# A routed mixture-of-experts block on one core: shared down projection moved behind the expert loop, one-hots laid out by rank, rounding moved to DVE, PSUM home of the slot table changed

## What was changed

The rounding of the context is done by DVE alone, first half and then second half. Units u0 to u4 stay in the routing; u5 is placed on PE behind places, on ACT behind the first rows_high and on POOL behind the first six gathers. All of shared_down is placed behind the expert loop on PE, and all eight sums (vector_out) are done by DVE in the loop over chunks at the end. shared_out and add_chunk are gone. oh_j is laid out with the rank outside, so that the product for one rank reads 135 adjacent columns; ACT reads oh_s by stride to make it. oh_p keeps its layout. The slot table is accumulated in bank 6 in place of bank 0, and each chunk's 8 products wait for that chunk alone. The eighth home of the loads of planes is early_c in place of s_int.

```diff
-        oh_j = oh_j_f[:, :].bitcast(fp16).rearrange("p (c j k) -> p c j k", c=C, k=TOPK)
+        oh_j = oh_j_f[:, :].bitcast(fp16).rearrange("p (c k j) -> p c k j", c=C, k=TOPK)
-        homes = [(early, 3), (xc, 2), (oh_j_f, 2), (s_int_f, 1)]
+        homes = [(early, 3), (xc, 2), (oh_j_f, 2), (early_c, 1)]
-        SHARED = ["u0", "u1", "u2", "d0", "u3", "d1", "u4", "d2", "u5", "d3", "d4", "d5", "d6", "d7"]
-        ONE_HOTS_AT = {"u3": [0], "d1": [1, 2], "u4": [3, 4], "d2": [5, 6], "u5": [7]}
+        ONE_HOTS_AFTER = {3: range(0, 3), 4: range(3, C)}
...
             for r in range(R):
                 sp.wait_ge(y_st[r], quads * 16 + 16)
+            sp.wait_ge(sh_int, 2 * NS)
+            sp.wait_ge(glo_ok, quads * R + 3)
...
-            pool.wait_ge(cv_ok, C * KB)
-            pool.wait_ge(cm_ok, 1)
-            pool.tensor_tensor(cv[:, 0:HALF_C], cv[:, 0:HALF_C], cm[:, 0:HALF_C], ALU.add).then_inc(cq_ok, 1)
-            pool.wait_ge(cq_ok, 1)
-            pool.tensor_tensor(cq_flat[:, 0:HALF_C], cv[:, 0:HALF_C], cm[:, 0:HALF_C], ALU.subtract).then_inc(cq_ok, 1)
...
+            for u in range(2 * NS - 1):
+                shared_product(u)
             for r in range(R):
                 pool.wait_ge(gidx_ok, r + 1)
                 gather(pool, r)
             for f in range(2):
                 pool.wait_ge(gidx_ok, R + f + 1)
                 gather(pool, f)
+            shared_product(2 * NS - 1)
...
-                    act.activation(oh_j[:, c, :, :], oh_s[:, c, :, :], ACT.Copy,
+                    act.activation(oh_j[:, c, :, :], oh_s[:, c, :, :].rearrange("p j k -> p k j"), ACT.Copy,
                                    scale=token1[:, c:c + 1]).then_inc(ohj_ok, 1)
...
             for f in range(2):
                 act.wait_ge(rT_ps, f + 1)
                 rows_high(act, f)
+            shared_gate(act, 2 * NS - 1)
...
-            step(v.tensor_tensor(cv[:, HALF_C:], cv[:, HALF_C:], cm[:, HALF_C:], ALU.add))
-            settle()
-            v.tensor_tensor(cq_flat[:, HALF_C:], cv[:, HALF_C:], cm[:, HALF_C:], ALU.subtract).then_inc(cq2_ok, 1)
+            for h in range(2):
+                es = slice(h * HALF_C, (h + 1) * HALF_C)
+                step(v.tensor_tensor(cv[:, es], cv[:, es], cm[:, es], ALU.add))
+                settle()
+                v.tensor_tensor(cq_flat[:, es], cv[:, es], cm[:, es], ALU.subtract).then_inc(cq_ok, 1)
...
-            for c in range(HC, C):
-                vector_out(v, c)
-                if c < HC + 2:
-                    weights_low(v, number(v, first_nths[c - HC]), c - HC, c - HC + 1)
+            for f in range(2):
+                weights_low(v, number(v, first_nths[f]), f, f + 1)
...
-            v.wait_ge(sh_fin, HC)
-            v.wait_ge(sh_fin_v, HC)
             for c in range(C):
+                vector_out(v, c)
                 v.wait_ge(back_in[c], 16)
...
+                v.wait_ge(sh_fin_v, c + 1)
                 v.tensor_tensor(fin[:, c, :], fin[:, c, :], back[c][:, 0, :], ALU.add).then_inc(y_sum, 1)
...
-                if c >= HC + 2:
-                    pe.wait_ge(sh_fin_v, c - HC - 1)
-                elif c >= 2:
-                    pe.wait_ge(sh_outc, c - 1)
+                if c >= 2:
+                    pe.wait_ge(sh_fin_v, c - 1)
...
-            def places():
-
-                pe.wait_ge(cw_ok, 2)
-                for n in range(C * 8):
-                    c = n // 8
-                    if n % 8 == 0:
-                        pe.wait_ge(ohj_ok, c + 1)
-                        pe.wait_ge(ohp_ok, c + 1)
-                    ins = pe.matmul(bank[0][:, 0:COLS], oh_p[:, c, :, n % 8], oh_j[:, c, :, n % 8], start=(n == 0), stop=(n == C * 8 - 1))
-                ins.then_inc(tab_ps, 1)
+            def places(c):
+
+                pe.wait_ge(ohj_ok, c + 1)
+                pe.wait_ge(ohp_ok, c + 1)
+                for k in range(TOPK):
+                    ins = pe.matmul(bank[6][:, 0:COLS], oh_p[:, c, :, k], oh_j[:, c, k, :],
+                                    start=(c == 0 and k == 0), stop=(c == C - 1 and k == TOPK - 1))
+                if c == C - 1:
+                    ins.then_inc(tab_ps, 1)
...
-            between = {"u2": [counts], "d0": [cumulate], "u3": [slot_experts, ranks], "d3": [places]}
-            for what in SHARED[1:]:
-                (shared_gate_up if what[0] == "u" else shared_down)(int(what[1]))
-                for routing in between.get(what, []):
-                    routing()
+            for u in range(1, NS):
+                shared_gate_up(u)
+            counts()
+            cumulate()
+            shared_gate_up(NS)
+            slot_experts()
+            ranks()
+            shared_gate_up(NS + 1)
+            for c in range(C):
+                places(c)
+            shared_gate_up(NS + 2)
...
             gate_up(0)
+            pe.wait_ge(sh_act, 2 * NS)
+            pe.wait_ge(sh_up, 2 * NS)
...
             loop_over_quads(pe, quads, quad)
+
+            pe.wait_ge(cw_ok, 2)
+            pe.wait_ge(y_ok, quads * R)
+            for c in range(C):
+                shared_down(c)
```

More of the change, by code:

```diff
@@ L176, in xattn_moe_kernel @@
         s_int = sb("s_int", [P, 2 * NS, TH])
-        s_out = sb("s_out", [P, 2, H])
         fin = x1
@@ L195, in xattn_moe_kernel @@
         RANKS = TOPK * H
-        s_int_f = s_int[:, :, :].rearrange("p u t -> p (u t)")
-        homes = [(early, 3), (xc, 2), (oh_j_f, 2), (s_int_f, 1)]
+        homes = [(early, 3), (xc, 2), (oh_j_f, 2), (early_c, 1)]
         back = [home[:, n * RANKS:(n + 1) * RANKS].rearrange("p (k h) -> p k h", k=TOPK) for home, count in homes for n in range(count)]
@@ L204, in xattn_moe_kernel @@
         ld_c, ld_gate, ld_bias, ld_sh = (sem(n) for n in ("ld_c", "ld_gate", "ld_bias", "ld_sh"))
-        cqs_ok, dqq_ok, qs_ok, qv_ok, cq2_ok = (sem(n) for n in ("cqs_ok", "dqq_ok", "qs_ok", "qv_ok", "cq2_ok"))
+        cqs_ok, dqq_ok, qs_ok, qv_ok = (sem(n) for n in ("cqs_ok", "dqq_ok", "qs_ok", "qv_ok"))
         made = sem("made")
@@ L217, in xattn_moe_kernel @@
         sh_fin_v = sem("sh_fin_v")
-        sh_gu, sh_act, sh_up, sh_int, sh_out, sh_outc, sh_fin = (
-            sem(n) for n in ("sh_gu", "sh_act", "sh_up", "sh_int", "sh_out", "sh_outc", "sh_fin"))
+        sh_gu, sh_act, sh_up, sh_int, sh_out = (sem(n) for n in ("sh_gu", "sh_act", "sh_up", "sh_int", "sh_out"))
         row_in = [sem(f"row_in{r}") for r in range(R)]
@@ L281, in gather @@
                 bounds_check=T + R * P - 1, oob_is_err=True).then_inc(row_in[r], 16)
-        def add_chunk(pool, c):
-            pool.wait_ge(sh_outc, c + 1)
-            pool.tensor_tensor(fin[:, c, :], s_out[:, c % 2, :], x1[:, c, :], ALU.add).then_inc(sh_fin, 1)
         def vector_out(v, c):
@@ L289, in vector_out @@
             v.tensor_tensor(fin[:, c, :], OB[c % 2][:, 0:H], x1[:, c, :], ALU.add).then_inc(sh_fin_v, 1)
[L291 to L295, removed]
         def rows_high(act, b):
@@ L481, in _, with shared_product @@
                 pool.tensor_tensor(att[:, ATT_BUFFER[c], :], att[:, ATT_BUFFER[c], :], x_sb[:, c, :], ALU.add).then_inc(tx_ok, 1)
[L483 to L491, removed]
+            def shared_product(u):
+                pool.wait_ge(sh_act, u + 1)
+                pool.wait_ge(sh_up, u + 1)
+                w = SW[u % NS]
+                pool.tensor_tensor(s_int[0:w, u, :], s_silu[0:w, u % 2, :], s_up[0:w, u % 2, :], ALU.mult).then_inc(sh_int, 1)
+            for u in range(2 * NS - 1):
+                shared_product(u)
             for r in range(R):
@@ L568, in _ @@
                     "p (c e) -> p c e", c=HC), ACT.Sigmoid).then_inc(score_ok, 1)
[L570 to L575, removed]
+            for u in range(2 * NS - 1):
+                shared_gate(act, u)
+                if u == NS:
                     for h in range(2):
@@ L578, in _ @@
                         act.activation(maskT[:, h * TH:(h + 1) * TH], bank[0][0:E, 0:TH], ACT.Copy).then_inc(maskT_ok, 1)
-                for c in ONE_HOTS_AT.get(what, []):
+                for c in ONE_HOTS_AFTER.get(u, []):
                     act.wait_ge(ohs_ok, c + 1)
-                    act.activation(oh_j[:, c, :, :], oh_s[:, c, :, :], ACT.Copy,
+                    act.activation(oh_j[:, c, :, :], oh_s[:, c, :, :].rearrange("p j k -> p k j"), ACT.Copy,
                                    scale=token1[:, c:c + 1]).then_inc(ohj_ok, 1)
@@ L897, in _ @@
             v.wait_ge(tab_ps, 1)
-            step(v.scalar_tensor_tensor(padv[:, :], bank[0][:, 0:COLS], 0.0,
+            step(v.scalar_tensor_tensor(padv[:, :], bank[6][:, 0:COLS], 0.0,
                                         pad_at[:, :, :].rearrange("p q r -> p (q r)")[:, 0:COLS], ALU.is_equal, ALU.mult))
             settle()
-            v.scalar_tensor_tensor(idx_tab[:, :], bank[0][:, 0:COLS], -1.0, padv[:, :], ALU.add, ALU.add).then_inc(tabs_ok, 1)
```

(6 more changed lines are left out.)

## The computation

```python
x = x + xattn(layernorm(x), ctx)      # both operands rounded to fp8 with one scale per 128 elements, then a product
h = layernorm(x)                      # 1024 tokens, 256 wide
scores = sigmoid(h @ gate_w.T)        # 64 experts, 8 groups; 4 groups kept, then the 8 best experts of a token
for each expert e:                    # inner width 176
    y += (silu(h @ Wg[e].T) * (h @ Wu[e].T)) @ Wd[e].T * weight[token, e]
shared = (silu(h @ Sg.T) * (h @ Su.T)) @ Sd.T        # inner width 352
out = x + y + shared
```

## The kernel as it stood

| | us |
|---|---|
| median of 3 runs | 402.13 (394.56 to 403.12) |
| the profiled execution | 397.52, its span 395.8 |
| PE busy | 278.8 (70%) |
| DVE busy | 260.7 (66%) |
| POOL busy | 227.8 (58%) |
| ACT busy | 209.1 (53%) |
| mean DMA rate over the span | 162 GB/s |

### One profiled run, no edit

The page is one execution under the profiler, slowest core; times in us unless marked ns, Lnnn a source line. Parts: engine busy times, 40 slices in busy tenths (PEclk is TensorE's granted clock), DMA queues, the critical chain, the costliest instruction groups (busy, mean ns, idle before and its releaser), DMA issues.

```text
span 395.8 us, 8350 instructions
## 1 busy us (share of the span) xinstructions
PE 278.8 (70%) x1499; PEld 222.0 (56%) x1500; DVE 260.7 (66%) x831; ACT 209.1 (53%) x507; POOL 227.8 (58%) x221
## 2 busy tenths in 40 slices
PE   0003399789998979888986979797988888980000
PEld 0002174445577868667875868687867777770000
DVE  3899889797036757665664766574765675661497
ACT  1242434149106868665775857575876776771000
POOL 8034302224035877777777777877777777786000
PEclk9999999799579999998999999898999999997555
DMA  7600020006214363566657777887566666333995
GB/s 233 231 0 0 1 97 12 0 0 192 81 40 139 113 220 123 166 171 207 193 169 216 221 223 270 273 245 222 173 194 202 206 194 183 99 118 114 354 422 179
DMA packets 30008, 64.28 MB, mean 162 GB/s; under 512 B 4652, under 2 KB 16972, under 8 KB 28972
## 3 DMA queue, kind: packets, MB, share of 16 engines
q1 hardware_dynamic: 20012, 34.90, 27.2%
q0 software_dynamic: 9984, 29.24, 23.9%
HBM read 49.18 MB, written 14.94 MB: 162 GB/s over the span
## 4 chain that ended last, share of the span: by engine, by line
PE 36%; DMA 24%; DVE 14%; issue 9%; POOL 3%; ACT 3%; POOLq 1%; DVEq 1%; ACTq 0%; SPq 0%
DMA rows<-xfw,gidx 22%; PE bank L1093 11%; PE bank L1130 7%; PE bank L1087 4%; PE bank L1068 4%; PE bank L1017 3%; PE bank L1005 3%; PE bank L1116 3%; POOL planes L510 2%; DMA early<-planes 1%; DVE gtop L782 1%; ACT early_t L615 1%; DVE early L939 1%; DVE x L945 1%; ACT r_hi L299 1%
## 5 line engine op out<-in xcount | busy, mean ns | idle before, releaser
L278 POOL DMA_INDIRECT rows<-xfw,gidx x90 | 98.8, 1097 | 44.8 <-issue 18.6
L510 POOL DMA_INDIRECT planes<-early_cq,sidx x84 | 95.6, 1138 | 25.7 <-issue 15.9
L319 DVE TENSOR_TENSOR gu_lo<-early_c,gu_hi 128x704 fp32r<-128x704 f32 x87 | 77.9, 895 | 42.0 <-ACT gu_hi L315 41.4
L1130 PE MATMUL bank<-d_ring,early_c 88*128 x336 | 89.7, 390 | 0.0
L315 ACT ACTIVATE gu_hi<-early_c 128x704 fp32r x87 | 68.0, 782 | 0.0
L1130 PEld LDWEIGHTS bank<-d_ring,early_c 88*128 88x128 f32 x336 | 59.3, 194 | 8.1 <-issue 1.2
L1093 PE MATMUL bank<-gu_hi,r_hi 128*128 128x352 f32 x170 | 62.8, 370 | 0.5 <-DVE r_lo L325 0.5
L325 DVE TENSOR_TENSOR r_lo<-bank,r_hi 128x256 fp32r<-128x256 f32 x86 | 36.4, 423 | 36.4 <-ACT r_hi L299 35.9
L1087 PE MATMUL bank<-ident,rows 128*128 128x128 f32 x172 | 35.5, 288 | 30.5 <-DMA rows<-xfw,gidx 28.9
L1093 PE MATMUL bank<-gu_hi,r_lo 128*128 128x352 f32 x170 | 56.0, 329 | 0.0
L1093 PE MATMUL bank<-gu_lo,r_hi 128*128 128x352 f32 x170 | 55.7, 328 | 0.0
(11 more groups left out here) (199 smaller groups left out, 355.0 us busy)
## 6 DMA issues: line engine op xcount, KB each, us to landing
early_c<-w_gu SPq DMA_DIRECT2D x37, 352.0 KB, 3.7
d_ring<-w_down SPq DMA_DIRECT2D x36, 176.0 KB
early<-planes SPq DMA_DIRECT2D x3, 1024.0 KB, 7.2
xc<-planes SPq DMA_DIRECT2D x2, 1024.0 KB, 12.5
oh_j_f<-planes SPq DMA_DIRECT2D x2, 1024.0 KB, 16.3
rows<-xfw,gidx POOLq DMA_INDIRECT x90
planes<-early_cq,sidx POOLq DMA_INDIRECT x84
xc<-x SPq DMA_DIRECT2D x2, 512.0 KB, 4.2
```

The costliest lines, as they stand in the source:

```text
L278: pool.indirect_dma_start(out=rows[:, r, :], out_offset=None, in_=xfw, in_offset=bass.IndirectOffsetOnAxis(ap=gidx[:, r:r + 1], axis=0), b ...
L319: v.tensor_tensor(gu_lo[:, b:b + 1, :], gu_ring[:, bass.ds(nth % R, 1), :], gu_hi[:, b:b + 1, :].bitcast(fp32), ALU.subtract).then_inc(glo ...
L510: pool.indirect_dma_start(out=planes, out_offset=bass.IndirectOffsetOnAxis(ap=sidx[:, place:place + 1], axis=0), in_=y[:, r, :], in_offset ...
L1130: ins = pe.matmul(OB[b][:, 0:H], iT[:, b, s, :], d_ring[:, place, s, :], start=(s == 0), stop=(s == 1))
```

## Measured

Run time went down by 1.2%.

| | before | changed |
|---|---|---|
| median of 12 runs each, same chips | 398.23 us (394.56 to 403.12) | 393.35 us (390.7 to 396.73) |
| profiled execution, its span | 395.8 us | 390.4 us |

The ratio of the times is 0.9876, 95% interval 0.9847 to 0.9905: the changed kernel is 1.2% or some 5 us faster. The forecast was 389.4 us. The measured time is inside its range of 382 to 396 and the gain is beyond the noise, but it is half of the 10 us that the sum gave; by the 2% bound it counts as no change, a case that the forecast had given 0.30.

What follows compares the result with a forecast made beforehand. PE alone was taken to bound 74 to 119 us, then gathers, PE and POOL's issues, with DVE's folds at the end. Terms -2.0 - 10.7 + 0.3 + 2.45 = -9.95, from a mean of 399.3, gave 389.4 us; range 382 to 396.

Steps and rivals of the forecast that it cites:

- the 2% bound: Whole kernel: about 2% (8 us) is what a measurement can tell from no change; chance of same 0.30.
- rival C: Expert loop gives part back, with u5 and three slots at the lower clock: -3.3 us in all, 396; chance 0.15.
- The bound: Chain is PE alone from 74 to 119 us; places' products cost 245 ns each while DVE and POOL stand.
- Part 1: Context rounding on DVE alone: without POOL beside them L733 and L668 shorten, -2.0 us, bounds -0.7 and -2.4.
- The bound of -0.7: Context rounding: smallest gain, if POOL's first attention sum must wait for DVE's last rounding; -2.0 us was taken.
- Parts 2 to 4: Routing up to the table: u3 earlier, ACT's strided copies 1.95 us, places' products 0.11 us; table 10.7 us earlier.
- the stride price: ACT's strided copy in the routing: 1.81 ns an element as on PE, so 1.95 us a copy; forecast's chance 0.50.
- rival A: ACT's strided read in the routing is free: table 15.2 us earlier, -13.5 in all, 385.9; chance 0.20.
- Rival B: In places the weights' stride sets the 245 ns, so PE ends 2.0 us behind ACT: -8.9, 390.4; chance 0.10.
- Part 5: From table to loop: u5 stands there, 5.2 us on PE, ACT's and POOL's shares fit into gaps; +0.3 us together.
- Part 6: The end: DVE gets eight sums from PSUM, seven count, +2.45 us; PE's chunks stay covered, folds 3.13 us apart.
- The loop: Expert loop, from 119 to 366 us: none of its instructions is changed; 84 slots in about 245 us.

Runs made afterwards that it cites:

- the probe: Changed kernel plus extra unused ACT, DVE and PE instructions behind the expert loop, reading adjacent or by stride; pace per read measured, 243 ns a product with strided moving side.
- the direct pair: Changed kernel without PE's wait ahead of its register loads, run beside the changed kernel on one chip: 391.96 us against 393.85.
- layout_back: Changed kernel with the oh_j layout undone, ACT copying adjacent elements and PE reading its moving side by stride: 394.23 us, ratio 0.9826 to the kernel before.
- after: The changed kernel itself, with the whole change against the kernel before: 393.35 us, ratio 0.9876.
- no_pe_wait: Changed kernel without PE's wait for ACT's last shared-expert unit ahead of its register loads: 390.83 us, ratio 0.9807 to the kernel before.
- dve_kmajor: Changed kernel without PE's wait and with DVE's comparison written by rank, so nobody reads by stride: 389.2 us, ratio 0.9753 to the kernel before.

## Afterwards

### Why the prediction came out as it did

The path and the signs were right; one wait was overlooked, and several other terms were too favourable, by 0.2 to 1.6 us. That the time lies in the forecast's own range of 386 to 394 is luck of the base: the sum was taken from a mean of 399.3 us, and the kernel before has a median of 398.2. From there the sum gives 388.3, 5 us less than was measured, and its own range ends at 393. The wide range ends at 396 for rival C, a loss at the start of the loop, and such a loss is what came, by another way.

**The bound.** Right: the 245 ns of a product were the moving reads (243 in the probe, against 61 with adjacent columns), at either clock, and places held DVE and POOL. In the kernel before, a product of places lasts 404 to 430 ns and begins 245 ns behind the last; the stretch from 97 to 100 us, granted 1.00, touches 14 of them, and that from 105 to 108 us, granted 0.50, 14 too. When the forecast was made, that the reads set the pace was the author's estimate.

**Part 1.** The mechanism was right, L733 and L668 fell as said (3.25 to 1.23 us, 2.83 to 0.68). The size was 1.8 us for 2.0 forecast, the same alone and in the changed kernel, if it is taken from a fixed instruction; on the axis of the two profiles it looks like 1.6 at the attention sum and 1.3 at the mask. The bound of -0.7 was named for a POOL sum that has to wait for DVE's last rounding: it did, and this cost 0.2 us and not 1.3.

**Parts 2 to 4.** Three terms were small by a little, all on one side. ACT's copy cost 2.15 us and not 1.95: PE's 1.81 ns (a product's 245 ns over its 135 columns) was taken for ACT, where no run shows it; ACT has 1.99, and eight copies make 1.6 us. u3 ran at the lower clock up to its last product (granted 0.50 to 79.5 us; 6.4 us, 5.4 forecast); it began 0.5 us earlier than forecast, so ACT's second maskT copy was done 0.4 us later against the mask. And from the last copy to the table it took 1.2 us, not 0.9: the products were 0.116 us apart (101.61 to u5's first at 102.54), as forecast, but the last one's own end was left out. Together 2.3, for the 2.1 that the ledger misses. The choice between the free read and the stride price was right, and rival A was rightly the lesser: had ACT's read been free, the table would by estimate have come over 6 us earlier (DVE's last oh_s is done at 93.6; a copy of 1.13 and 1.2 us for the products follow). Rival B, that the weights' stride sets the 245 ns, is refuted by the 61 ns of the probe: the 46 ns by which a weight load by stride is longer (144 for 98) do not show in the pace. That they would add nothing to the 0.11 us of a product was the author's estimate.

**Part 5 is the step that failed.** The forecast looked at ACT's and POOL's queues behind u5 and found a gap for each. It did not look at PE's: the two waits that the change adds on PE stand ahead of two register loads and the loop's branches, which had until then run beside the first gate_up. ACT's u5 ends at 111.75, and PE then still has 2.25 us of loads and branches to do. Without the wait the stretch is 4.70 us again, as before the change; with it 7.87. Against the +0.3 of the forecast this is 2.8 of the 4.5 us that the sum was off. In the time of the whole kernel the wait costs 1.9 us in the direct pair. u5 itself took 5.8 us (5.2 forecast) and ended before the first rows, as said. Behind PE's idle 2.65 us the granted clock was also lower, which makes the first full slot 0.8 us longer in gate_up (granted 1.00 up to 111.3, 0.50 from 114.0 to 116.9; without the wait 1.00 from 113.2 to 116.0); rival C had this, for one slot and not three.

**Part 6.** Right: folds are 3.11 us apart in place of 2.78, 2.3 us in all (2.45 forecast), and DVE never waits for PE. In the changed kernel's timeline d3 starts behind the sum that frees its bank (366.42, chunk 1) and ends at 369.89, before DVE wants it (372.64, the sum of chunk 3):

```profile
366.42 0.42 DVE L281 TENSOR_TENSOR x<-bank,x 128x256 f32<-128x256 f32 x1
...
366.99 2.90 PE L991 MATMUL bank<-sd_sb,s_int 128*128 128x256 f32 x6 [12.14 <-DVE x L281]
...
369.53 0.41 DVE L281 TENSOR_TENSOR x<-bank,x 128x256 f32<-128x256 f32 x1
...
372.64 0.42 DVE L281 TENSOR_TENSOR x<-bank,x 128x256 f32<-128x256 f32 x1
```

**The loop.** Forecast unchanged; it is 0.9 us shorter than before in one profile and 1.1 longer in the second one of the same kernel. Over all profiled kernels it lies between 231.0 and 236.3 us with no change in its instructions. What sets this difference stays open.

### What to carry to other kernels

The stride of 16 bytes was paid here by whichever engine read by it, 1.8 ns a read on PE and 2.0 on ACT: before moving a stride from one engine to another, price it on the engine that takes it, and ask whether the producer can write in the reader's order. When a change adds a wait, list what is queued behind it on the same engine, register loads and branches too: 0.9 us of them showed beside a running product and 2.25 behind a wait. A stage that looks bound by one slow instruction may be bound by the order around it: undoing the layout took back at most 1.5 of 8.6 us. But the worth of one part measured with the other in place is not its worth alone: two parts that shorten the same path overlap, and both orders must be run to share the gain out.

### What the runs showed of the hardware beyond what was expected

Products that wait for their reads did not hold the clock up here. In the kernel before, PE's products followed each other without a pause from 104 to 112.5 us, and the granted clock was 0.50; in the probe it was 0.50 from 358.5 to 362.5 us with PE busy all the time, behind a stretch at 1.00 with adjacent reads. In layout_back, u5 behind such a stage starts at 0.50 (granted from 103.8 to 107 us) and takes 5.68 us for its eight products, where u4, granted 1.00, had 3.63.

POOL's issue of a gather took 1.85 us where DVE's gu_lo (two operands in SBUF) ran beside it, against 1.01 to 1.04 for its neighbours; this was seen in the timelines of three kernels (after, no_pe_wait, dve_kmajor) and not tested by itself.
